# Index bases, extra units and output order of a pairwise-interaction kernel on one core

**Trace summary.** The page is one execution under the profiler, slowest core; times in us unless marked ns, Lnnn a source line. Parts: engine busy times, 40 slices in busy tenths (PEclk is TensorE's granted clock), DMA queues, the critical chain, the costliest instruction groups (busy, mean ns, idle before and its releaser), DMA issues.

```text
span 194.5 us, 4583 instructions
## 1 busy us (share of the span) xinstructions
PE 178.0 (92%) x1900; PEld 84.6 (44%) x1900; DVE 139.8 (72%) x179; ACT 125.7 (65%) x226; POOL 99.6 (51%) x113
## 2 busy tenths in 40 slices
PE   4999849778897999999999999999999999999692
PEld 5999312122332323343434333433435343559660
DVE  4022456664499994969988699979699986979740
ACT  7701455675768696797778796786976687560632
POOL 2477777777777777777777777777000000000000
PEclk9999987999999999999999999999999999999999
DMA  1321111110011141111141111511001300000000
GB/s 18 57 33 30 27 27 27 29 30 24 24 32 27 30 78 32 30 27 27 37 72 27 27 30 27 77 34 28 11 0 17 40 3 0 5 0 3 3 0 0
DMA packets 16565, 5.10 MB, mean 26 GB/s; under 512 B 14548, under 2 KB 14881, under 8 KB 16545
## 3 DMA queue, kind: packets, MB, share of 16 engines
q0 software_dynamic: 3328, 3.41, 7.1%
q1 hardware_dynamic: 12980, 1.40, 5.5%
q10 hardware_dynamic: 237, 0.01, 0.1%
HBM read 3.77 MB, written 0.00 MB: 19 GB/s over the span
## 4 chain that ended last, share of the span: by engine, by line
PE 63%; DVE 6%; ACT 3%; issue 1%; DVEq 0%
PE z_ps L372 32%; PE s_ps L386 17%; PE g_ps L409 5%; PE tr_ps L349 4%; DVE prod L673 1%; PE z_ps L499 1%; ACT hid L551 1%; PE tr_ps L409 1%; PE tr_ps L357 1%; ACT L605 1%; DVE pooled_i L720 1%; PE z_ps L513 1%; DVE pooled L741 1%; DVE pooled_i L735 0%; PE g_ps L504 0%
## 5 line engine op out<-in xcount | busy, mean ns | idle before, releaser
L333 POOL DMA_INDIRECT emb<-in_L_rec_emb_table,rows_all x104 | 98.4, 947 | 36.2 <-issue 31.4
L551 ACT ACTIVATE hid<-z_ps,att_bias 128x872 f32<-128x872 f32 (+1 forms) x96 | 90.3, 989 | 37.8 <-PE z_ps L372 37.4
L673 DVE TENSOR_TENSOR prod<-tr_ps,emb_t 128x2496 f32<-128x2496 f32 x32 | 88.2, 2755 | 31.1 <-ACT emb_t L523 15.6
L372 PE MATMUL z_ps<-prod,att_w 64*64 64x436 f32 (+1 forms) x768 | 84.6, 549 | 8.9 <-DVE prod L675 7.6
L372 PEld LDWEIGHTS z_ps<-prod,att_w 64*64 64x64 f32 x768 | 23.7, 133 | 46.3 <-issue 24.3
L386 PE MATMUL s_ps<-hid,att_d_slide 128*32 128x325 f32 x512 | 41.7, 444 | 0.0
L386 PEld LDWEIGHTS s_ps<-hid,att_d_slide 128*32 128x32 f32 x512 | 13.4, 109 | 31.7 <-issue 19.4
L522 ACT COPY emb_t<-tr_ps 128x208 f32<-128x208 f32 x32 | 10.9, 339 | 14.3 <-PE tr_ps L349 14.3
L349 PEld LDWEIGHTS tr_ps<-ident,emb 128*128 128x128 f32 x64 | 6.6, 141 | 14.3 <-issue 14.2
L349 PE MATMUL tr_ps<-ident,emb 128*128 128x128 f32 x64 | 12.5, 294 | 0.0
L409 PE MATMUL g_ps<-att_diag,emb 128*64 128x104 f32 x192 | 11.2, 258 | 0.0
(11 more groups left out here) (103 smaller groups left out, 91.7 us busy)
## 6 DMA issues: line engine op xcount, KB each, us to landing
emb<-in_L_rec_emb_table,rows_all POOLq DMA_INDIRECT x104, 2.4
att_diag<-att_compact SPq DMA_DIRECT2D x16, 63.4 KB
w_sb<-in_L_rec_w SPq DMA_DIRECT2D x1, 128.0 KB
w_sb<-in_L_rec_w SPq DMA_DIRECT2D x1, 77.0 KB
b_sb<-in_L_rec_b SPq DMA_DIRECT2D x3, 0.5 KB
sx_main<-in_r_sx SPq DMA_DIRECT2D x1, 42.2 KB
att_w<-in_L_rec_att_w_W SPq DMA_DIRECT2D x2, 16.0 KB, 2.1
att_bias<-in_L_rec_att_w_b SPq DMA_DIRECT2D x2, 0.2 KB, 2.3
```

The costliest lines, as they stand in the source:

```text
L333: nc.gpsimd.indirect_dma_start(emb[:, 2 * v + kk, h, :], None, table.rearrange("f v d -> (f v) d"), bass.IndirectOffsetOnAxis(ap=rows_all[ ...
L372: mm = nc.tensor.matmul(z_ps[kk * A:(kk + 1) * A, 2 * (n % 2) + h, 0:width], att_w2[rows, :], cols[rows, kk, lo:lo + width], start=True, s ...
L551: nc.scalar.activation(hid[:, u % HID_RING, :, lo:lo + width], z_ps[:, 2 * (n % 2):2 * (n % 2) + 2, 0:width], ACT.Relu, bias=att_bias[:, : ...
L673: nc.vector.tensor_tensor(slot[:, :, 0:NFULL].rearrange("p x (s i) -> p x s i", i=F), left, right, ALU.mult).then_inc(prod_ready, 1)
```

**Timings so far.**

| | before |
|---|---|
| time, median of 3 | 195.98 us (195.84 to 199.93) |
| profiled execution, its own time | 196.32 us |
| its span in the profile | 194.5 us |
| mean granted TensorE clock | 0.991 of full speed |
| PE busy | 178.0 us (92%) |
| DVE busy | 139.8 us (72%) |
| ACT busy | 125.7 us (65%) |
| POOL busy | 99.6 us (51%) |
| chain that ended last: PE, DVE, ACT | 63%, 6%, 3% |

**Reference program.**

```python
B, F, V, D, A, ND = 512, 26, 12500, 64, 64, 13
embeds = emb_table[jnp.arange(F)[None, :], sx]          # [512, 26, 64], gathered rows
i1, i2 = np.triu_indices(F, k=1)                        # 325 pairs
bi = embeds[:, i1, :] * embeds[:, i2, :]                # [512, 325, 64]
a = jax.nn.relu(jnp.einsum('bpd,da->bpa', bi, att_w_W) + att_w_b)
scores = jnp.einsum('bpa,ao->bpo', a, att_d_W) + att_d_b
w = jax.nn.softmax(scores, axis=1)
att_out = jnp.sum(w * bi, axis=1)
x = jnp.concatenate([att_out, dx], axis=-1)             # [512, 77]
x = (x - mean(x)) * rsqrt(var(x) + EPS) * bn_gamma + bn_beta   # over the batch
x = relu(x @ w1 + b1); x = relu(x @ w2 + b2); x = relu(x @ w3 + b3)
out = sigmoid(x @ wf + bf)                              # [512]
```

**Patch.** Five things are changed. The row numbers: GpSimd's iotas now fill 104 partitions, DVE computes the table offsets there in four more operations, one matmul with the identity replaces the seven matmuls of each half, and both halves share one matmul with the clipped indices; the loads of the indices are split by half of the batch, the main ones on SP's queue and the spare ones on ACT's. Which samples are in which half is changed, so that each half of the output is contiguous. The copies of "A" stand ahead of the first relu of a pair on ACT. The extra units are not turned a second time: ACT copies the staged left factors into the PSUM bank and fills `emb_t` from the stage. ACT loads the Sqrt table ahead of its wait for the pooling, and the output goes out in two stores on SP instead of four on SP and ACT.

```diff
-        WARM_GATHER, WARM_PROD, WARM_SOFTMAX, WARM_NORM = 22, 14, 12, 18
+        WARM_GATHER, WARM_PROD, WARM_SOFTMAX, WARM_NORM = 20, 14, 12, 18
         for v in range(8, NU):
-            TURN_AT[v] = (v // 2 - 1, "P" if v in EXTRA_AT else "T")
-        TURN_AT[NU - 1] = (NPOS - 2, "E")
+            TURN_AT[v] = (v // 2 - 1, "T")
+        for v in EXTRA_AT:
+            del TURN_AT[v]
...
+        def main_sx(h):
+            return sx[h * BH:h * BH + MAIN_COLS, :].rearrange("(g c) f -> g c f", c=C)
...
         def _(sp):
-            sp.dma_start(sx_main[:, :, :], sx[N_EXTRA:B, :].rearrange("(g c) f -> g c f", c=C)).then_inc(main_loaded, 16)
-            sp.dma_start(sx_spare[:, 0:2, :], spare_sx(0, 2)).then_inc(spare_loaded, 16)
+            for h in range(H):
+                g = slice(h * NS * KM, (h + 1) * NS * KM)
+                sp.dma_start(sx_main[g, :, :], main_sx(h)).then_inc(main_loaded, 16)
...
-            sp.wait_ge(prob_ready, 1)
-            sp.dma_start(out_main(0), prob_main(0)).then_inc(stored, 16)
-            sp.dma_start(out_extra(0), prob_extra(0)).then_inc(stored, 16)
-            sp.wait_ge(prob_ready, 2)
-            sp.dma_start(out_main(1), prob_main(1)).then_inc(stored, 16)
-            sp.wait_ge(stored, 16 * 2 * H)
+            for h in range(H):
+                sp.wait_ge(prob_ready, h + 1)
+                sp.dma_start(out[h * BH:(h + 1) * BH].rearrange("(a n) -> a n", a=1),
+                             prob[:, h * BH:(h + 1) * BH]).then_inc(stored, 16)
+            sp.wait_ge(stored, 16 * H)
...
         def _(pool):
+            nc.gpsimd.iota(run_i[:, :, :], pattern=[[0, C], [1, SPARE]], base=0, channel_multiplier=SPARE).then_inc(iota_made, 1)
             nc.gpsimd.iota(main_i[:, :, :], pattern=[[0, C], [V, F]], base=0, channel_multiplier=0).then_inc(iota_made, 1)
-            nc.gpsimd.iota(run_i[:, :, :], pattern=[[0, EXTRA], [V, F]], base=0, channel_multiplier=0).then_inc(iota_made, 1)
...
         def _(pe):
             def pool_batch(q):
+                if 2 * q + 1 in EXTRA_AT:
+                    pe.wait_ge(rows_back, EXTRA_AT.index(2 * q + 1) + 1)
...
-            pe.wait_ge(ones_made, 4)
             pe.wait_ge(bases_made, 2)
-            for t in range(NS):
-                ...
+            nc.tensor.matmul(tr_ps[1][:, 0:NG], first_rows[:, :, :].rearrange("p c j -> p (c j)"),
+                             ident[0:NG, 0:NG], start=True, stop=False)
+            pe.wait_ge(main_step, 3)
+            pe.wait_ge(spare_step, 3)
+            nc.tensor.matmul(tr_ps[1][:, 0:NG], sx_clip[:, :, :].rearrange("p c j -> p (c j)"),
+                             ident[0:NG, 0:NG], start=False, stop=True).then_inc(rows_turned, 1)
...
         def _(act):
+            def spread_spare(v):
+                nc.scalar.copy(tr_ps[v % 2][:, 0:X * Q],
+                               extra_stage[:, :, :, :].rearrange("p k c j -> p (k c j)")).then_inc(left_ready, 1)
+                src = extra_stage[:, :, :, :].rearrange("p k c j -> p (k c) j")
+                dst = emb_t[:, v, :, :]
+                nc.scalar.copy(dst[:, :, 0:F], src[:, :, 0:F]).then_inc(emb_t_ready, 1)
+                nc.scalar.copy(dst[:, :, F:FW], src[:, :, 0:FW - F]).then_inc(emb_t_ready, 1)
...
             def at_place(p, place):
                 for v in at(TURN_AT, p, place):
                     spread(v)
-                    if v not in EXTRA_AT:
-                        spread_extra(v)
+                    spread_extra(v)
                 for v in at(UNTURN_AT, p, place):
+                    act.wait_ge(staged, EXTRA_AT.index(v) + 1)
                     rows_again(v)
+                    act.wait_ge(rows_back, EXTRA_AT.index(v) + 1)
+                    spread_spare(v)
...
-            act.dma_start(sx_spare[:, 2:C, :], spare_sx(2, C)).then_inc(spare_loaded, 16)
+            for h in range(H):
+                g = slice(h * NS * KM, (h + 1) * NS * KM)
+                act.dma_start(sx_spare[g, :, :], spare_sx(h)).then_inc(spare_loaded, 16)
...
                 u = 2 * p
+                at_place(p, "A")
                 relu(u, 0)
-                at_place(p, "A")
                 relu(u, 1)
...
             exponentials(LAST)
+            nc.scalar.preload_act_table(ACT.Sqrt)
...
-            act.wait_ge(prob_ready, H)
-            act.dma_start(out_extra(1), prob_extra(1)).then_inc(stored, 16)
...
         def _(dve):
-            ... (five memsets of the old bases, their copies)
+            dve.wait_ge(iota_made, 1)
+            nc.vector.tensor_scalar(run_quot[:, :, :], run_i[:, :, :], 1.0 / F, 0.5 / F, ALU.mult, ALU.add).then_inc(run_step, 1)
+            dve.wait_ge(iota_made, 2)
+            nc.vector.tensor_copy(first_rows[:, :, 0:F], main_i[:, :, :]).then_inc(bases_made, 1)
+            ...
+            nc.vector.scalar_tensor_tensor(out=first_rows[:, :, F:Q], in0=run_rem[:, :, :], scalar=float(V), in1=run_wrap[:, :, :],
+                                           op0=ALU.mult, op1=ALU.add).then_inc(bases_made, 1)
...
+            dve.wait_ge(rows_turned, 1)
+            rows_by_s = rows_all[:, :].rearrange("p (h s k) -> p s h k", h=H, s=NS)
+            turned_by_s = tr_ps[1][:, 0:NG].rearrange("p (h s k) -> p s h k", h=H, s=NS)
             for t in range(NS):
-                ...
+                nc.vector.tensor_copy(rows_by_s[:, t], turned_by_s[:, t]).then_inc(rows_ready, 1)
...
-                for v in [v for v in range(1, NU) if TURN_AT[v][0] == p]:
+                for v in [v for v in range(1, NU) if (UNTURN_AT if v in EXTRA_AT else TURN_AT)[v][0] == p]:
...
-                    (two strided copies of the dense features out of g_ps)
+                    nc.vector.tensor_copy(feat[D:FEA, :], g_ps[D:FEA, :]).then_inc(dx_ready, 1)
```

More of the change, by code:

```diff
@@ L39 @@
 NG = NS * H * KM
-N_EXTRA = NS * H * C * EXTRA
 EXTRA_AT = (7, 13, 19, 25, 29, 31)
@@ L55 @@
 assert NU * X * H == B and C * Q == 128 and H * D == 128 and NFULL + F // 2 == NPAIR
-assert EXTRA * F == KM * SPARE and N_EXTRA + NG * C == B
+assert EXTRA * F == KM * SPARE and H * (KM * NS * C + NS * C * EXTRA) == B
 def column(v):
@@ L94, in afm_kernel @@
         dx_rows = sb("dx_rows", [128, 2 * H, FEA])
[L97 to L102, removed]
+        main_i = sb("main_i", [NG, C, F], I32)
+        run_i = sb("run_i", [NG, C, SPARE], I32)
+        run_quot = sb("run_quot", [NG, C, SPARE], I32)
+        run_rem = sb("run_rem", [NG, C, SPARE])
+        run_wrap = sb("run_wrap", [NG, C, SPARE])
+        first_rows = sb("first_rows", [NG, C, Q])
         zero = sb("zero", [128, 1])
@@ L143, in afm_kernel @@
         tr_ps = [ps(f"tr_ps{i}", [128, 512]) for i in range(2)]
-        rows_bank = (tr_ps[1], g_ps)
         l2_ps, l3_ps = (g_ps, tr_ps[0]), (tr_ps[1], s_ps)
@@ L149, in afm_kernel @@
         iota_made = sem("iota_made")
+        run_step = sem("run_step")
         bases_made = sem("bases_made")
-        ones_made = sem("ones_made")
         diag_zeroed = sem("diag_zeroed")
@@ L166, in afm_kernel @@
         rows_back = sem("rows_back")
+        left_ready = sem("left_ready")
         turned = sem("turned")
@@ L236, in diag_piece, with spare_sx @@
             copy(att_diag[quad, b % 2, 0:m, c, :], att_compact[quad, 0:m, :]).then_inc(ready, 16)
-        def spare_sx(lo, hi):
-            rows = sx[lo * NG * SPARE // F:hi * NG * SPARE // F, :].rearrange("(c e) f -> c (e f)", c=hi - lo)
+        def main_sx(h):
+            return sx[h * BH:h * BH + MAIN_COLS, :].rearrange("(g c) f -> g c f", c=C)
+        def spare_sx(h):
+            rows = sx[h * BH + MAIN_COLS:(h + 1) * BH, :].rearrange("(c e) f -> c (e f)", c=C)
             return rows.rearrange("c (g q) -> g c q", q=SPARE)
[L243 to L253, removed]
         feat_h = feat[:, :].rearrange("p (h n) -> p h n", h=H)
@@ L327, in _ @@
                     for h in range(H):
-                        g = (m // UM * H + h) * KM + 2 * (m % UM) + kk
+                        g = (h * NS + m // UM) * KM + 2 * (m % UM) + kk
                         if (m, kk, h) == (0, 0, 0):
@@ L340, in turn @@
             def turn(v):
[L341 to L344, removed]
+                pe.wait_ge(gathered[MAIN_AT.index(v)], 2 * H * 16)
                 if v >= 2:
@@ L395, in pool_batch @@
                 pe.wait_ge(diag_ready, (b + 1) * 16 * C)
+                if 2 * q + 1 in EXTRA_AT:
+                    pe.wait_ge(rows_back, EXTRA_AT.index(2 * q + 1) + 1)
                 if q == 0:
-                    pe.wait_ge(dx_ready, 2)
+                    pe.wait_ge(dx_ready, 1)
                 elif q == 10:
@@ L418, in pool_last @@
                 pe.wait_ge(compact_ready, LAST + 1)
+                pe.wait_ge(rows_back, NS * UE)
                 for n in range(2 * lo, 2 * hi):
@@ L439, in at_place @@
                 for v in at(TURN_AT, p, place):
-                    if UNTURN_AT.get(v) == (p, place):
-                        unturn(v)
                     turn(v)
```

(46 more changed lines are left out.)

**After the run.** New time over old: 0.962, so faster.

The changed kernel takes 188.51 us (median of 5, 188.40 to 190.09) against 195.98 before: ratio 0.962, 95% interval 0.957 to 0.966. The first profiled execution was the one of 190.09 us: one gather landed 4.02 us after its start in it, where 2.4 is the median, and PE waited 1.90 us for it.

A forecast was written before the change was run, and what follows sets the result against it. The prediction took gathers to bound the kernel until about unit 7, then PE; 1.1 + 0.8 + 0.6 + 0.5 + 0.7 = 3.7 us, from 195.98 to 192.3 us, range 190.2 to 194.9.

The forecast's parts named there:

- the gathers bound the kernel: First units: one gather starts every 1.25 us, 5 us per unit, and units wait for them until about unit 7.
- The start: Before the first unit: indices ready sooner, gathers begin near 5.6 us instead of 6.76, a gain of 1.1 us.
- the copies that ACT now makes ahead of the relu: Copies of "A" on ACT, ahead of a pair's first relu: no gain counted in the sum.
- The extra units: Left factors copied by ACT instead of a second turn on PE: 0.6 us at unit 7, 0.6 for the other five.
- Unit 7: Its product, starting only at 55.13 us before, can follow unit 6 directly: 0.6 us.
- the single copy of the dense features: Behind unit 7, one copy of dense features: 0.2 us.
- The rival: ACT's added second ahead of the relu stalls PE in all six pairs, about 6 us; time about 199 us; slower 0.04.
- The Sqrt load: Near the end: the table load runs until 183.44 us while the variance is there at 182.89; 0.5 us gained.
- The stores: At the end: last store starts near 191.6 us instead of 192.38, behind two others; 0.7 us gained.

**Why the prediction was too small.**

The direction was right and the sum was half of what came: 3.7 us forecast, 7.5 measured (ratio 0.962, 0.957 to 0.966). The main cause of the gain is the start. PE's first turn (the transposition of the first unit's gathered rows) came 4.9 us sooner, at 12.02 instead of 16.96 us, and that lead was kept, because the first units had not been waiting for the gathers. With ACT's moved copies put back behind the relu in the changed kernel, so that they give nothing, the product of unit 0 is 4.7 us ahead of the kernel before, those of units 8 and 12 are 5.2 ahead, and the time is 188.63 us, 0.4 more than that of the changed kernel run again.

The step that failed is the sentence that the gathers bound the kernel until about unit 7. A gather starts every 1.25 us, so a unit's four take 5.0, and that looked like the limit. But the products of units 1 to 6 before started every 5.6 us, and among PE's waits in that profile there is none for a gather. What paced them was a loop: the product on DVE (2.9 us) is waited for by the first round of `hidden`, the multiplication with the attention weights, on PE (0.9 to the turn), behind which stands the next unit's turn (0.44), behind which stood a relu on ACT (until 0.6 after the turn), and then the copies until the next product (0.7). The test: with nothing but a shorter warm-up (the matmuls without a use that keep PE busy until the gathers land) in the kernel before, the gathers starting at the same 6.76 us, the first product came 2.54 us sooner, the lead stayed at 2.5 through all units, and the time fell from 196.23 to 193.81 us.

Two terms were wrong by that step. The start was put at 1.1 us, for the sooner gathers (1.23 measured); but the first turn had also been standing behind 7.35 us of warm-up matmuls, which began only at 9.78 us, behind PE's work on the row numbers of both halves, and ended after its rows were there. They now begin at 4.79 and end before the rows land, so the turn won 4.9. And the copies that ACT now makes ahead of the relu were put at nothing; moved alone in the kernel before they took the time from 196.23 to 194.95 us, 0.5 to 0.7 at each of the units 1, 3 and 5, less a first turn that came 0.44 later in that execution.

With both, the product of unit 8 is 7.1 us ahead, and only then do the gathers bind: PE waits 0.36 us for those of unit 9 and 1.08 for those of unit 11, with work of unit 8 queued behind, and at unit 12 the lead is 5.5. So the gains of the start and of the copies do not add, and their shares are not to be told apart further: holding the first turn back by 2.9 us with a longer warm-up in the changed kernel cost 0.9 us, and putting the copies back cost 0.3 to 0.4, not 1.3. No run put back the whole 4.9 us of the start.

The extra units were put at 1.2 us in all (0.6 at unit 7 and 0.6 for the others). With the second turn put back the time rose by 0.8; in the profiles 0.4 of it is one gather that landed later, and 0.5 the change itself: 1.0 us gained from unit 14 to the statistics, 0.5 lost at unit 13, where ACT's copies hold a relu and PE waits 0.86 for it. Unit 7 gained 0.27 us (its product starts 2.85 us after that of unit 6 instead of 3.12) and the single copy of the dense features, put at 0.2, gained 0.09 (4.33 instead of 4.42 to the product of unit 8); both went into the wait for the gathers. The rival, a stall of PE at every extra unit, happened at unit 13 alone.

The Sqrt load was put at 0.5 and measures 0.53 (1.86 to 1.33 us between statistics and features). The stores were put at 0.7 and measure 1.40: the last one no longer waits 0.84 for two others on SP's queue, and its issue takes 0.25 us instead of 0.68. These two were read from the traces alone; no run undid them.

The account of the span: 4.92 at unit 0, +1.84 by unit 5 (copies, some 0.1 of it the clock), +0.35 by unit 8 (unit 7 and the dense features), -1.6 by unit 12 (gathers), -0.49 at unit 13, +1.04 to the statistics, +0.53 and +1.40 at the end: 8.0 of 194.5 us.

**What to carry to other kernels.**

Before a stage is called bound by its loads, compare the interval at which its units really start with the interval of the loads, and look for the load among the waits of the engine that would wait; where the interval is longer and the wait is missing, a loop over engines sets the pace, and any delay ahead of its first turn is paid whole. Filler work that keeps an engine busy until data arrive is part of that delay if it outlasts the arrival. And a lead won at the start is worth only as much as the next limit leaves: find that limit first, since gains ahead of it don't add.

**What the runs showed of the hardware.**

The warm-up matmuls run at two paces. In the kernel before (windows of one microsecond, these matmuls alone: busy time and count, with those still running at a window's edge counted twice, then granted clock, DMA share, GB/s) 6 to 7 were seen in each from 10 to 14 us and 11 to 12 from 15 on, all with a granted clock of 1.00, the level of 2.4 GHz:

```profile
13.00:14.00 1.00, 1.00 (x7) 1.00 0.14 33
14.00:15.00 1.00, 1.00 (x9) 1.00 0.12 29
15.00:16.00 1.00, 1.00 (x12) 1.00 0.02 4
```

In the run with the shorter warm-up 20 of them took 4.60 us, 0.23 each; the 28 behind the first turn of the kernel before took 3.29, 0.12 each. Before the warm-up PE had done 32 matmuls of 52 columns, from 2.44 us on. The Trainium skill, "TensorE: Matmul & The Clock Gate", section "Part 1: The HAM clock gate", says that an idle array runs at 1.2 GHz and a busy one at 2.4; the two paces agree with it, the granted clock of these rows doesn't show it. For the runs it meant that half of the warm-up took 4.60 us and not half of 7.35, and so two of the expected sizes were off.

In the kernel before the granted clock fell to 0.50, the level of 1.2 GHz, from 28.5 to 31 us, after PE had waited 2.54 us for product 1; as a mean over five microseconds (busy time and count of PE, PEld, DVE, ACT and POOL, then granted clock, DMA share, GB/s):

```profile
25.00:30.00 5.00, 3.15 (x22) 1.18 (x26) 2.36 (x3) 2.06 (x6) 3.78 (x5) 0.81 0.11 27
```

In the profile of the changed kernel that is read here it stayed at 1.00. This is not where the gain comes from: between products 2 and 3 it is 5.73 us before, and 5.62 with the clock at 1.00 and the copies at the same place (the changed kernel with the copies put back). That run has a wait of 2.5 us in these units too, and no fall.

The store of one whole half of the output took 0.25 us to issue; those of parts in several runs took 0.66 to 0.76.
